# The last stage of an attention and LoRA kernel on eight cores: ScalarE scales the other entry, VectorE's difference is dropped, GpSimd waits for the weights, and the written-out orders of all engines change

## The chip, the cores and the metric

The kernel runs on one Trainium2 chip, on all 8 cores, with no exchange between them. The metric is the device time in microseconds of the slowest core. A time in the traces is counted from the core's first instruction.

## What is computed

```python
xn = layernorm(x)                            # x: (2, 2048, 2048) = (entry n, channel c, position l)
q = transpose(xn, (2, 0, 1))                 # per position l: two rows of 2048 channels
prob = softmax(einsum('lnc,lmc->lnm', q, q) / sqrt(c))      # 2 x 2 per position
s = xn + transpose(einsum('lnm,lmc->lnc', prob, q), (1, 2, 0))
base = einsum('bsd,od->bso', xn, W_base) + b_base
w = sparsemax(einsum('bsd,ed->bse', xn, W_router) + b_router)            # 8 experts
expert = einsum('bser,bse,ero->bso', einsum('bsd,edr->bser', xn, lora_A), w, lora_B)  # rank 16
out = x + s * silu(base + expert)
```

With two entries the attention is, for entry 0, y0 + p (y1 - y0) with one weight p for each position, and for entry 1 the same with y0 and y1 exchanged. So two weights for each position are all that the softmax gives. s is twice y plus such a difference; the kernel makes half of s and puts the factor 2 into the product with the gate.

## The kernel before

**Split.** A core owns 512 of the 2048 channels in both entries (1024 rows, eight tiles of 128 rows, tiles 0 to 7) and half of the positions as outputs (8 blocks `ob` of 128). The dots of the softmax run over all channels, so each core also reads the other 24 tiles; tiles 2p and 2p + 1 are the two entries of pair p. A tile comes as `xo` (the core's own half of the positions, `load_own`, a ring of 10) and `xr` (the rest, `load_rest`, a ring of 5), 512 KB each.

**Stages.** Statistics of each tile on VectorE (`stats`) or, for seven tiles, on ScalarE (`row_sums`, `row_squares`); factors on GpSimd (`factors`, `pair_factors`); the own tiles are normalised and turned by TensorE (`transposes`), and split into two f16 parts (`tile_hi` on ScalarE, `tile_lo` on VectorE). `hidden(t)` makes the router's and LoRA's products of a tile, `mix(tb)` the sparsemax and `mixed_transposes(tb)` turns its result. Weights W come by blocks into a raw ring of 2 (`load_w`), are scaled by a power of two found from their sum of squares, and split (`weights_hi` on ScalarE, `weights_lo` on VectorE, a ring of 3 blocks). That sum is made by `squares(b, h)` on ScalarE for each half of the block; `total(b)` on TensorE (a few columns) sums over partitions, and `block_scale(b)` on VectorE makes the scale. `base(f, k0, k1)` is the main product of group f = 0 to 15 (a block ob and a half tb of the 1024 rows): three f16 matmuls of 512 columns for each k, 16 steps of k; `lora(f)` adds three more and ends the group; `gate(f)` on ScalarE applies silu to it. Group 15 is done in two halves.

**The dots.** For each pair, ScalarE's `entry0(p)` and VectorE's `products(p)` give products and differences, ScalarE's `diff_squared(p)` the squares; GpSimd's `fold(r)` adds those of two pairs, in two instructions (n = 0 waits for products, n = 1 for the squares), and TensorE's `reduce(r)` sums them into one bank, r = 0 to 7. A slot of `xo` comes free for the next `load_own` with a fold or a reduce. After reduce(7) come `dots_copy` (ScalarE), `dots` (TensorE turns them), `weights_of_entries` on VectorE with `exponentials` on ScalarE, which end in `hp`, a column of weights for each entry and block.

**Last stage**, for each f: `put_together(f)` on GpSimd adds the two f16 parts into y (a ring of 8 slots, freed by `store`), VectorE's `difference(f)` takes y1 - y0, `half_s(f)` adds hp times the difference to each entry, `times_gate(f)` multiplies by the gate, and `add_x(f)` (on GpSimd for 11 groups, on VectorE for the rest) adds x, which `load_xt(f)` brings. `store(f)` writes the group.

**What sets the order.** Each engine runs a list of calls written out by hand, strictly in this order: the lists of SyncE (which issues every DMA), GpSimd, ScalarE, VectorE and TensorE. Semaphores tie them together. A call that waits stops all that stands behind it in its list. These lines matter:

```python
total(b):       pe.wait_ge(s_ssq, 3 * (b - GRAMS + 1))         # after squares(b, 1) on ScalarE
reduce(r):      pe.wait_ge(s_fold, 2 * r + n + 1)              # n = 0, 1
load_own(t):    before = t - XRING                             # ring of 10
                if before // 2 % 2 == 0: sp.wait_ge(s_fold, 2 * (before // 4) + before % 2 + 1)
                else:                    sp.wait_ge(s_red, before // 4 + 1)
load_w(b, h):   sp.wait_ge(s_wlo, ...)                         # the half of W b - 2 is split
put_together(f): f == 0: pool.wait_ge(s_red, 8); f >= 8: pool.wait_ge(s_st[f % 8], ...)
```

## Time and profile before

| | |
|---|---|
| time, median of 3 runs | 266.22 us (263.92 to 266.87) |
| the profiled execution | 265.18 us |
| its span on the slowest core (core 2) | 263.4 us |
| spans of the 8 cores | 255.7, 261.5, 263.4, 258.9, 262.8, 257.7, 262.1, 255.7 us |
| busy on core 2 | TensorE 238.7 (91%), VectorE 229.0 (87%), ScalarE 155.4 (59%), GpSimd 128.2 (49%) |
| HBM read, written | 47.78 MB, 4.19 MB; 197 GB/s over the span |
| DMA by slices of 6.6 us | nine tenths or more from the second slice on to 145 us, but for six in 79 to 86; eight, six and seven in 145 to 165, nine to 178, then four and less |
| a load of x_nat, from issue to landing | 10.3 (own) and 11.6 us (rest), median |

The span runs from the first to the last instruction of a core; the time of the execution has 1.8 us more around it. A share of busy time is a mean over the whole span; what a stage waits for is read in the views in order of time. The profile is of one execution on its slowest core; rows of other cores say so.

### The profile page before, as it was taken

Reading aid. Unit: us, or ns where it says so; the run is one execution under the profiler, and the core shown is the slowest. Engines: PE = TensorE matmul, PEld = TensorE weight load, DVE = VectorE, ACT = ScalarE, POOL = GpSimd, SP = SyncE. Lnnn points to the kernel's source line nnn. Section 1 sums busy time; section 2 is a strip of 40 time slices with the busy share of each in tenths; the row PEclk is TensorE's granted clock in tenths of the full one; section 3 lists DMA queues with packets and bytes.
Section 4 is the critical chain, followed back from the end, with each engine's and each line's share of the span. In section 5 each row is a group of like instructions: output and inputs, shape, how many; then the busy total and the mean of one; then the engine's idle time right before and its main releaser. Section 6 shows DMA issues by size and latency. Waiting matters only on the chain.

```text
span 263.4 us, 4501 instructions; the slowest of 8 cores (255.7 to 263.4 us)
## 1 busy us (share of the span) xinstructions
PE 238.7 (91%) x1567; PEld 140.3 (53%) x1567; DVE 229.0 (87%) x396; ACT 155.4 (59%) x258; POOL 128.2 (49%) x227
## 2 busy tenths in 40 slices
PE   0488899999999999799999999999579999999992
PEld 0267788989785654344434443443234444444681
DVE  0699999999899989879999896949675899999996
ACT  1038399398799996787979788197594410110100
POOL 2330022269404743707851987167485864585740
PEclk9999999999999999999999999999959999999999
DMA  5999999999996999999999867994203013918523
GB/s 97 290 272 332 236 258 272 209 187 326 260 142 130 281 174 289 277 230 300 259 185 278 246 159 208 165 338 177 80 0 99 23 60 73 303 66 254 176 106 122
DMA packets 17302, 52.27 MB, mean 198 GB/s; under 512 B 2176, under 2 KB 2688, under 8 KB 17280
## 3 DMA queue, kind: packets, MB, share of 16 engines
q1 hardware_dynamic: 17280, 51.99, 72.8%
q8 instruction: 13, 0.21, 0.4%
q14 instruction: 9, 0.07, 0.1%
HBM read 47.78 MB, written 4.19 MB: 197 GB/s over the span
## 4 chain that ended last, share of the span: by engine, by line
DVE 51%; DMA 15%; issue 9%; DVEq 8%; ACT 6%; POOL 4%; PE 4%; SPq 1%; POOLq 0%; ACTq 0%
DVE bn L847 13%; DMA xr<-x_nat 13%; DVE xo L1025 8%; DVE yt_lo L924 5%; DVEq L849 4%; DVE xo L1017 4%; DVE w_lo L914 4%; DMA xo<-x_nat 3%; ACT xo L661 2%; DVE xo L1011 2%; DVE xo L1004 2%; DVE mv L850 2%; ACT junk L624 2%; POOL rsq L478 1%; DVE xo L1002 1%
## 5 line engine op out<-in xcount | busy, mean ns | idle before, releaser
L1384 PE MATMUL z<-yt_lo,w_hi 128*128 128x512 f16 (+2 forms) x304 | 103.0, 343 | 0.2 <-issue 0.2
L1383 PE MATMUL z<-yt_hi,w_hi 128*128 128x512 f16 (+2 forms) x304 | 103.1, 344 | 0.0
L1385 PE MATMUL z<-yt_hi,w_lo 128*128 128x512 f16 (+2 forms) x304 | 102.9, 343 | 0.0
L504 POOL TENSOR_TENSOR xo<-xo 128x1024 f32<-128x1024 f32 x16 | 40.1, 2522 | 41.3 <-DVE xo L1011 25.2
L1383 PEld LDWEIGHTS z<-yt_hi,w_hi 128*128 128x128 f16 x304 | 30.5, 100 | 27.8 <-issue 4.6
L1385 PEld LDWEIGHTS z<-yt_hi,w_lo 128*128 128x128 f16 x304 | 30.0, 99 | 26.1 <-issue 1.4
L1384 PEld LDWEIGHTS z<-yt_lo,w_hi 128*128 128x128 f16 x304 | 30.0, 99 | 24.8 <-issue 1.6
L847 DVE BATCH_NORM_STATS2 bn<-xo 128x6 f32<-128x512 f32 x50 | 31.4, 671 | 12.1 <-DMA xo<-x_nat 12.1
L677 ACT ACTIVATE g<-z,bias,unscale 128x512 f32<-128x512 f32 (+1 forms) x16 | 11.8, 756 | 41.4 <-PE z L1395 41.4
L847 DVE BATCH_NORM_STATS2 bn<-xr 128x6 f32<-128x512 f32 x50 | 31.9, 679 | 3.6 <-DMA xr<-x_nat 3.6
L474 POOL TENSOR_SCALAR ve<-mv 128x2 f32<-128x2 f32 (+1 forms) x20 | 8.2, 408 | 52.2 <-DVE mv L850 44.1
L645 ACT ACTIVATE yt_hi<-tp 128x512 f16<-128x512 f32 x32 | 17.4, 591 | 19.2 <-PE tp L1259 19.2
L1279 PE MATMUL hb<-a_hl,yt_hi 128*128 128x272 f16 x128 | 23.3, 279 | 1.3 <-issue 1.1
L1025 DVE SCALAR_TENSOR_TENSOR xo<-xo,hp 128x256 f32<-128x256 f32 x32 | 23.9, 785 | 0.0
L514 POOL TENSOR_TENSOR xo<-yt_hi,yt_lo 128x512 f32<-128x512 f16 x16 | 20.4, 1294 | 6.6 <-PE red L1346 3.4
L914 DVE SCALAR_TENSOR_TENSOR w_lo<-w_raw,scale,w_hi 128x1024 f16<-128x1024 f32 (+1 forms) x20 | 22.2, 1130 | 1.2 <-ACT w_hi L607 1.2
L520 POOL TENSOR_TENSOR xo<-xo,xr 128x512 f32<-128x512 f32 x11 | 16.1, 1467 | 14.4 <-DVE xo L1033 9.0
L1281 PE MATMUL hb<-a_hl,yt_lo 128*128 128x136 f16 x128 | 22.8, 223 | 0.0
L607 ACT ACTIVATE w_hi<-w_raw,scale 128x1024 f16<-128x1024 f32 (+1 forms) x20 | 18.9, 966 | 4.7 <-DVE scale L885 4.6
L924 DVE TENSOR_TENSOR yt_lo<-tp,yt_hi 128x512 f16<-128x512 f32 x32 | 20.3, 676 | 0.0
L666 ACT ACTIVATE xo<-xo 128x1024 f32<-128x1024 f32 x16 | 16.5, 1048 | 5.4 <-DVE xo L1011 5.3
L1009 DVE SCALAR_TENSOR_TENSOR xo<-xo,rstd 128x1024 f32<-128x1024 f32 x12 | 17.1, 1421 | 2.7 <-ACT xo L661 2.7
(145 smaller groups left out, 382.6 us busy)
## 6 DMA issues: line engine op xcount, KB each, us to landing
xo<-x_nat SPq DMA_DIRECT2D x32, 512.0 KB, 10.3
xr<-x_nat SPq DMA_DIRECT2D x32, 512.0 KB, 11.6
w_raw<-w_t SPq DMA_DIRECT2D x16, 512.0 KB, 13.7
xr<-x_t SPq DMA_DIRECT2D x16, 256.0 KB, 4.2
out_t<-xo SPq DMA_DIRECT2D x15, 256.0 KB, 3.0
g<-a_t SPq DMA_DIRECT2D x2, 512.0 KB, 11.6
b_pre<-lora_b SPq DMA_DIRECT2D x1, 320.0 KB, 10.9
out_t<-xo SPq DMA_DIRECT2D x2, 128.0 KB, 1.9
```

Source lines behind the costliest of these rows:

```text
L504: q.tensor_tensor(second, second, first, ALU.add).then_inc(s_fold, 1)
L514: q.tensor_tensor(final(f)[1], yt_hi[:, ob, tokens(tb)], yt_lo[:, ob, tokens(tb)], ALU.add)\
L607: a(w_hi[:, b % WRING, part], w_raw[:, b % RAWRING, part], ACT.Copy, scale=scale[:, 2 + b:3 + b])\
L847: v.bn_stats(bn[:, slot, c, :], chunks(t, CH)[c])
L914: v.scalar_tensor_tensor(out=w_lo[:, b % WRING, part], in0=w_raw[:, b % RAWRING, part], scalar=one, in1=w_hi[:, b % WRING, part], op0=ALU. ...
L924: v.tensor_tensor(yt_lo[part], tp[i % TPBANKS][:, :].rearrange("p (k r) -> p k r", k=4), yt_hi[part], ALU.subtract).then_inc(s_lo, 1)
L1025: v.scalar_tensor_tensor(out=y, in0=d, scalar=hp[:, n * OB + ob:n * OB + ob + 1], in1=y, op0=ALU.mult, op1=ALU.add).then_inc(s_s, 1)
L1279: mm(hb[:, 0:2 * AUG], yt_hi[:, k, t * P:(t + 1) * P], a_hl[:, k, :, :].rearrange("p h r -> p (h r)"), start=(k == 0), stop=False)
L1281: last = mm(hb[:, 0:AUG], yt_lo[:, k, t * P:(t + 1) * P], a_hl[:, k, 0, :], start=False, stop=(k == KB - 1))
L1383: mm(out, w_hi[:, w, ks], yt_hi[:, k, cols], start=(k == 0 and (start == 0 or f == GROUPS - 1)), stop=False)
L1384: mm(out, w_hi[:, w, ks], yt_lo[:, k, cols], start=False, stop=False)
L1385: mm(out, w_lo[:, w, ks], yt_hi[:, k, cols], start=False, stop=False)
```

## The change

ScalarE gets `other_parts(f)`: for each entry n it writes hp times the other entry's y into a second half of the slot (128 x 512 in place of the 128 x 256 of the difference). `difference(f)` is gone. `half_s(f)` now multiplies y by `hq` = 1 - hp and adds the part, two instructions as before. `hp` has the same sign for both entries and raises the new semaphore `s_hp`; ScalarE's first other_parts and GpSimd's put_together(2) wait for it. All five lists are written in another order. The calls themselves are otherwise the same.

```diff
-            return xr[...], slot[:, 0:CH], slot[:, CH:CH + CH // 2]
+            return xr[...], slot[:, 0:CH], slot[:, CH:2 * CH]
 def put_together(f):
+                if f == 2:
+                    pool.wait_ge(s_hp, 1)
+            def other_parts(f):
+                ob, tb = groups[f]
+                if f == 0:
+                    act.wait_ge(s_hp, 1)
+                act.wait_ge(s_y, f + 1)
+                y, parts = entries(final(f)[1]), entries(final(f)[2])
+                for n in range(2):
+                    a(parts[n], y[1 - n], ACT.Copy, scale=hp[:, n * OB + ob:n * OB + ob + 1]).then_inc(s_part, 1)
 weights_of_entries, its end:
-                v.tensor_scalar(hp[:, 0:OB], arg[:, 0:OB], 0.5, None, ALU.mult)
-                v.tensor_scalar(hp[:, OB:2 * OB], arg[:, OB:2 * OB], -0.5, None, ALU.mult)
+                v.tensor_scalar(hp[:, :], arg[:, :], 0.5, None, ALU.mult).then_inc(s_hp, 1)
+                v.tensor_scalar(hq[:, :], arg[:, :], -0.5, 1.0, ALU.mult, ALU.add)
-            def difference(f):
-                dve.wait_ge(s_y, f + 1)
-                v.tensor_tensor(final(f)[2]..., y1, y0, ALU.subtract).then_inc(s_diff, 1)
 half_s(f), for n, y:
-                dve.wait_ge(s_diff, f + 1)
-                    v.scalar_tensor_tensor(out=y, in0=d, scalar=hp[...], in1=y, op0=ALU.mult, op1=ALU.add)
+                dve.wait_ge(s_part, 2 * f + 2)
+                    v.scalar_tensor_tensor(out=y, in0=y, scalar=hq[...], in1=parts[n], op0=ALU.mult, op1=ALU.add)
```

The orders, where the prediction speaks of them (before, then after):

```
TensorE  before: ... hidden(4) reduce(0) ... base(2,4,8) hidden(6) base(2,8,10) total(3) base(2,10,16) reduce(1) lora(2)
                 hidden(7) base(3,0,16) base(4,0,2) total(4) reduce(2) mixed_transposes(1) base(4,2,6) lora(3)
                 base(4,6,16) lora(4) ... base(7,0,10) total(5) base(7,10,14) reduce(4) base(7,14,16) lora(7)
                 base(8,0,2) reduce(5) ... base(9,0,16) reduce(6) lora(9) base(10,0,4) total(6) base(10,4,8) total(7)
                 base(10,8,14) reduce(7) base(10,14,16) dots lora(10) base(11,0,16) ...
TensorE  after:  ... transposes(4,3) hidden(3) reduce(0) ... hidden(6) base(2,2,4) total(3) ... base(2,4,10) hidden(7)
                 reduce(1) base(2,10,16) lora(2) base(3,0,4) mixed_transposes(1) base(3,4,16) base(4,0,2) total(4)
                 base(4,2,6) lora(3) base(4,6,16) reduce(2) lora(4) ... base(7,0,4) total(5) base(7,4,16) lora(7)
                 base(8,0,2) reduce(4) ... base(9,0,10) reduce(5) base(9,10,16) lora(9) reduce(6) base(10,0,12)
                 total(6) base(10,12,16) lora(10) reduce(7) base(11,0,2) dots base(11,2,8) total(7) base(11,8,16) ...
ScalarE  before: ... row_sums(23) entry0(10) row_squares(23) ... squares(6,0) gate(7) entry0(14) squares(6,1)
                 entry0(15) squares(7,0) diff_squared(14) squares(7,1) weights_hi(6,0) diff_squared(15)
                 weights_hi(6,1) weights_hi(7,0) weights_hi(7,1) dots_copy gate(8) exponentials gate(9) gate(10) ...
ScalarE  after:  ... row_sums(23) row_squares(23) ... gate(7) gate(8) squares(6,0) entry0(14) entry0(15) squares(6,1)
                 diff_squared(14) diff_squared(15) squares(7,0) weights_hi(6,0) weights_hi(6,1) dots_copy squares(7,1)
                 exponentials other_parts(0) gate(9) other_parts(1) weights_hi(7,0) other_parts(2) (3)
                 weights_hi(7,1) other_parts(4) to (8) gate(10) (11) (12) other_parts(9) (10) gate(13)
                 other_parts(11) to (15) gate(14) gate(15,0) gate(15,1)
VectorE  before: ... products(4) (5) ... stats(15) mix(1) mixed_lo(1) products(6) ... stats(31,0) stats(31,1)
                 weights_lo(5,1) products(14) (15) block_scale(6) weights_lo(6,0) block_scale(7) weights_lo(6,1)
                 weights_lo(7,0) weights_of_entries ...
VectorE  after:  ... stats(13,0) mix(1) ... stats(15) mixed_lo(1) products(4) (5) (6) ... weights_lo(5,0) (5,1)
                 stats(29,0) ... stats(31,1) products(14) (15) block_scale(6) weights_lo(6,0) (6,1)
                 weights_of_entries half_s(0) block_scale(7) times_gate(0) ... half_s(5) weights_lo(7,0) ...
SyncE    before: ... load_own(4) load_vectors load_w(2,.) ... load_own(13) load_rest(11) (12) load_w(4,0) ...
                 load_own(17) (18) (19) load_rest(20) load_own(20) load_rest(21) load_own(21) (22) (23)
                 load_rest(22) (23) ... load_w(7,1) load_xt(0) ...
SyncE    after:  ... load_own(7) load_vectors ... load_own(13) load_w(4,0) (4,1) load_rest(10) ... load_own(17)
                 load_rest(17) to (21) load_own(18) to (22) load_rest(22) (23) load_own(23) load_w(5,0) (5,1) ...
GpSimd: pair_factors(7) goes ahead of fold(2); in the last stage put_together and add_x alternate in another order.
```

## Rows read from the trace of the kernel before

**Rows 1.** The cores: span from first to last instruction, mean granted TensorE clock.

```profile
core 0: 255.7 us, clock 0.998
...
core 2: 263.4 us, clock 0.987
```

**Rows 2.** Core 2 in stretches: busy us (instructions) per engine, clock, DMA share, GB/s.

```profile
core 2: us, PE busy (x) PEld busy (x) DVE busy (x) ACT busy (x) POOL busy (x), PEclk, DMA share, GB/s
80.00:84.00 4.00, 4.00 (x22) 2.12 (x21) 3.92 (x6) 3.86 (x8) 1.29 (x1) 1.00 0.50 124
110.00:135.00 25.00, 23.63 (x116) 10.45 (x113) 22.60 (x45) 21.99 (x37) 12.97 (x24) 1.00 0.96 251
148.00:160.00 12.00, 12.00 (x64) 5.08 (x64) 11.18 (x15) 11.08 (x22) 10.75 (x5) 1.00 0.60 182
230.00:250.00 20.00, 20.00 (x108) 10.39 (x107) 20.00 (x23) 1.55 (x2) 13.88 (x11) 1.00 0.51 165
```

**Rows 3.** TensorE of core 2 in order of time: start, us, what, idle before.

```profile
182.66 0.38 PE L1383 MATMUL z<-yt_hi,w_hi 128*128 128x512 f16 x1
...
187.76 0.38 PE L1385 MATMUL z<-yt_hi,w_lo 128*128 128x512 f16 x1
192.38 0.56 PE L1327 MATMUL hb<-ssq,ones 128*128 128x3 f32 x2 [4.24 <-ACT junk_b L598]
...
194.03 0.63 PE L1383 MATMUL z<-yt_hi,w_hi 128*128 128x512 f16 x1
...
199.56 1.06 PE L1346 MATMUL red<-xo,ones 128*32 128x512 f32 x8
```

**Rows 4.** TensorE of cores 3 and 5 in the 16 us around that wait.

```profile
core 3: us, PE busy (x), PEclk, DMA share, GB/s
...
184.00:200.00 16.00, 13.91 (x63) 0.89 0.15 49
...
core 5: us, PE busy (x), PEclk, DMA share, GB/s
...
184.00:200.00 16.00, 14.46 (x70) 1.00 0.16 49
```

**Rows 5.** ScalarE of core 2 in order of time, ahead of total(7).

```profile
187.72 1.24 ACT L661 ACTIVATE xo<-xo,off,rstd 128x1024 f32<-128x1024 f32 x1 [2.75 <-POOL off L493]
...
190.85 1.04 ACT L595 ACTIVATE junk<-w_raw 128x1024 bf16<-128x1024 f32 x1
...
193.32 1.04 ACT L666 ACTIVATE xo<-xo 128x1024 f32<-128x1024 f32 x1
```

**Rows 6.** GpSimd of core 2: fold(0), then the two halves of fold(7).

```profile
58.89 4.69 POOL L504 TENSOR_TENSOR xo<-xo 128x1024 f32<-128x1024 f32 x2
...
191.71 2.35 POOL L504 TENSOR_TENSOR xo<-xo 128x1024 f32<-128x1024 f32 x1 [4.03 <-DVE xo L1011]
194.44 2.92 POOL L504 TENSOR_TENSOR xo<-xo 128x1024 f32<-128x1024 f32 x1 [0.37 <-ACT xo L666]
```

**Rows 7.** SyncE's queue of core 2 in order of time: the loads 26 and on.

```profile
150.64 7.18 SPq L275 DMA_DIRECT2D xo<-x_nat  x5
```

**Rows 8.** VectorE of core 2 from the dots to the weights hp.

```profile
202.50 0.17 DVE L978 TENSOR_SCALAR dsb<-tp 128x16 f32<-128x16 f32 x1 [2.59 <-PE tp L1355]
...
203.18 0.97 DVE L983 TENSOR_SCALAR ex<-arg 128x16 f32<-128x16 f32 x1
...
208.50 0.16 DVE L994 TENSOR_SCALAR hp<-arg 128x8 f32<-128x8 f32 x1
```

**Rows 9.** Groups of core 2, shapes apart: count, busy us, mean ns, idle before.

```profile
L1025 DVE SCALAR_TENSOR_TENSOR xo<-xo,hp 128x256 f32<-128x256 f32 x32 | 23.9, 785 | 0.0
...
L1033 DVE SCALAR_TENSOR_TENSOR xo<-xo,g 128x512 f32<-128x512 f32 x15 | 13.1, 871 | 0.0
...
L1017 DVE TENSOR_TENSOR xo<-xo 128x256 f32<-128x256 f32 x16 | 11.4, 711 | 0.1
```

**Rows 10.** The end of core 2: ScalarE's last gate, then VectorE's last four instructions.

```profile
258.31 0.56 ACT L677 ACTIVATE g<-tp,bias,unscale 128x256 f32<-128x256 f32 x1 [5.00 <-PE tp L1395]
...
259.45 0.75 DVE L1033 SCALAR_TENSOR_TENSOR xo<-xo,g 128x256 f32<-128x256 f32 x2
260.12 0.75 DVE L1041 TENSOR_TENSOR xo<-xo,xr 128x256 f32<-128x256 f32 x2
```

More of the change, by code:

```diff
@@ L360, in _ @@
             load_own(13)
+            load_w(4, 0)
+            load_w(4, 1)
+            load_rest(10)
             load_rest(11)
             load_rest(12)
-            load_w(4, 0)
             load_rest(13)
             load_rest(14)
+            load_rest(15)
             load_own(14)
             load_own(15)
-            load_w(4, 1)
+            load_rest(16)
             load_own(16)
-            load_rest(15)
-            load_rest(16)
+            load_own(17)
             load_rest(17)
@@ L401, in _ @@
             load_rest(30)
+            load_own(30)
             load_own(31)
@@ L782, in _ @@
             weights_hi(4, 1)
-            gate(3)
+            entry0(8)
             gate(4)
-            entry0(8)
             entry0(9)
+            gate(5)
+            entry0(10)
             row_sums(23)
-            entry0(10)
             row_squares(23)
+            squares(5, 0)
+            squares(5, 1)
             diff_squared(8)
             diff_squared(9)
-            gate(5)
+            diff_squared(10)
             entry0(11)
-            diff_squared(10)
-            squares(5, 0)
-            squares(5, 1)
+            weights_hi(5, 0)
             row_sums(25)
+            weights_hi(5, 1)
             diff_squared(11)
+            gate(6)
             row_squares(25)
-            weights_hi(5, 0)
-            gate(6)
-            weights_hi(5, 1)
             entry0(12)
@@ L808, in _ @@
             row_squares(28)
+            gate(7)
+            gate(8)
             squares(6, 0)
-            gate(7)
             entry0(14)
+            entry0(15)
             squares(6, 1)
-            entry0(15)
+            diff_squared(14)
+            diff_squared(15)
             squares(7, 0)
-            diff_squared(14)
+            weights_hi(6, 0)
+            weights_hi(6, 1)
+            dots_copy()
             squares(7, 1)
-            weights_hi(6, 0)
-            diff_squared(15)
-            weights_hi(6, 1)
+            exponentials()
+            other_parts(0)
+            gate(9)
+            other_parts(1)
             weights_hi(7, 0)
+            other_parts(2)
+            other_parts(3)
             weights_hi(7, 1)
-            dots_copy()
-            gate(8)
-            exponentials()
-            gate(9)
+            other_parts(4)
+            other_parts(5)
+            other_parts(6)
+            other_parts(7)
+            other_parts(8)
             gate(10)
@@ L828, in _ @@
             gate(12)
+            other_parts(9)
+            other_parts(10)
             gate(13)
+            other_parts(11)
+            other_parts(12)
+            other_parts(13)
+            other_parts(14)
+            other_parts(15)
             gate(14)
@@ L1101, in _ @@
             stats(7, 0)
+            stats(7, 1)
             tile_lo(4, 3)
@@ L1104, in _ @@
             tile_lo(5, 1)
-            stats(7, 1)
             mix(0)
@@ L1136, in _ @@
             stats(15, 1)
-            mix(1)
             mixed_lo(1)
+            products(4)
+            products(5)
             products(6)
             block_scale(4)
+            stats(17, 0)
             products(7)
-            stats(17, 0)
             stats(17, 1)
@@ L1446, in _ @@
             hidden(3)
-            transposes(4, 3)
-            base(0, 14, 16, half=1)
-            base(1, 0, 2, half=1)
+            reduce(0)
             transposes(5, 0)
             transposes(5, 1)
-            base(1, 2, 6, half=1)
+            base(1, 4, 8, half=1)
+            hidden(4)
             transposes(5, 2)
+            base(1, 8, 12, half=1)
             transposes(5, 3)
-            base(1, 6, 12, half=1)
-            hidden(4)
-            reduce(0)
             mixed_transposes(0)
-            base(1, 12, 14, half=1)
+            base(1, 12, 16, half=1)
@@ L1460, in _ @@
             transposes(6, 0)
             transposes(6, 1)
+            transposes(6, 2)
             hidden(5)
-            transposes(6, 2)
             transposes(6, 3)
-            base(1, 14, 16, half=1)
-            base(2, 0, 2)
             transposes(7, 0)
             transposes(7, 1)
+            base(2, 0, 2)
+            hidden(6)
+            base(2, 2, 4)
+            total(3)
             transposes(7, 2)
-            base(2, 2, 4)
+            transposes(7, 3)
             lora(0)
@@ L1472, in _ @@
             lora(1)
-            transposes(7, 3)
-            base(2, 4, 8)
-            hidden(6)
-            base(2, 8, 10)
-            total(3)
+            base(2, 4, 10)
+            hidden(7)
+            reduce(1)
             base(2, 10, 16)
-            reduce(1)
             lora(2)
-            hidden(7)
-            base(3, 0, 16)
+            base(3, 0, 4)
+            mixed_transposes(1)
+            base(3, 4, 16)
             base(4, 0, 2)
             total(4)
-            reduce(2)
@@ L1489, in _ @@
             base(4, 6, 16)
+            reduce(2)
             lora(4)
-            base(5, 0, 14)
+            base(5, 0, 8)
             reduce(3)
-            base(5, 14, 16)
+            base(5, 8, 16)
             lora(5)
```

299 lines of the change are left out of this document (141 added, 158 removed).

## The prediction

> **What bounds the kernel now.** I read the cores first, then core 2 in stretches, then each engine in order of time around the places that the stretches point to. The cores [rows 1] are far apart for one program: 255.7 us on core 0, 263.4 us on core 2, and the slowest sets the time. The reader is to see that the difference is in one place. In core 2's stretches [rows 2] TensorE is busy all the time in the stretches shown but one (23.63 of 25 us). In order of time [rows 3] it stops once more after 187.76 + 0.22, for 4.24 us, in front of the tiny matmuls of total(7), and afterwards a 512-column matmul starts only every 0.43 us (0.63 us long instead of 0.38), where it is 0.216 us otherwise. So the granted clock went to the lower of its two levels (1.2 instead of 2.4 GHz) for about 13 matmuls, some 2.7 us lost. 4.2 + 2.7 = 6.9 us is most of the 7.7 us between core 2 and core 0. Cores 3 and 5 [rows 4] scale it: 16 - 13.91 = 2.1 us idle with mean clock 0.89, that is 16 x 0.22 = 3.5 us at half speed, 1.8 us lost; 16 - 14.46 = 1.5 us idle with no loss. So a wait under about 1.5 us costs itself, one above 2 us nearly twice that.
>
> What makes total(7) wait is ScalarE's queue [rows 5]: squares(7, 1) at 190.85 stands behind entry0(15) at 187.72, which itself waited 2.75 us for GpSimd's factors of the last pair of rows. In the last stage VectorE is busy without a gap (20.00 of 20 us in 230 to 250 [rows 2]). But TensorE is too, and the end hangs on both: the last gate ends at 258.87 and VectorE comes to times_gate(15) at 259.45 [rows 10]. VectorE alone is late by a hair.
>
> **The totals of W 6 and 7.** A step of k (three 512-column matmuls) takes 0.648 us: from 182.66 to 187.98 are eight of them and total(6) of 0.13 [rows 3]. total(6) moves from after 4 steps of base(10) to after 12, 5.2 us later, at 190.4; squares(6, 1), now behind entry0(15), ends by 187.72 + 1.13 + 1.15 + 0.4 = 190.4. That is a tie and I take zero, with up to 1 us above. total(7) moves behind reduce(7) and dots, into base(11). squares(7, 1) goes behind dots_copy, 3.9 + 1.3 + 0.6 us of TensorE's work ahead of total(7), against 0.6 + 1.15 + 0.4 us of ScalarE's; covered, and uncovered it would cost as the old wait did. W 6 is wanted only in base(12), 10 us on, W 7 in base(14).
>
> **What is late next: reduce(7).** It stood behind 14 steps of base(10) and a stop; now it stands behind 16 steps and lora(10) (0.65) without one. TensorE reaches it at 182.66 + 10.37 + 0.13 + 0.65 = 193.8. It needs both halves of fold(7): today 191.71 to 194.06 and 194.44 to 197.36 [rows 6]. entry0(15), products(15) and with them the first half stay where they are. diff_squared(15) ran at 193.32 [rows 5] behind a weights_hi; it now stands ahead of the weights, so the second half starts at 194.1 and ends between 196.4 and 197.0; I take 196.8. The first half of reduce(7) (0.5 us) runs meanwhile. TensorE thus idles 0.3 + 2.2 = 2.5 us, and reduce(7) ends at 197.3 instead of 199.56 + 1.06 = 200.6: -3.3 us. Of what follows, two steps and lora(10) are already done and total(7) comes behind: -1.3 - 0.65 + 0.13 = -1.8 us. The idle time is just above core 3's, so I add its loss of clock behind the stop, +1.8 us (bounds: 0, as core 5, and 2.7, as core 2).
>
> **The last stage.** Removed: 16 differences, 11.4 us of VectorE [rows 9]. The two half_s keep their form (two tensors read, one written), so their 785 ns stay. ScalarE gets 32 copies of 256 columns. The trace has no such copy; a gate of that size takes 0.56 us [rows 10], so at most 18 us on an engine that is busy 1.55 of 20 us [rows 2], and per group 1.1 us where VectorE takes 2 x 0.785 + 0.87 = 2.4. GpSimd's put_together(2) waits for hp. Behind it stand all further put_togethers and add_x; other_parts(2) waits for them, but a put_together is shorter than VectorE's 2.4 us per group. The small instructions that make hp last from 202.50 to 208.66, with single ones at 0.97 us where the like take 0.16 [rows 8]: GpSimd is at work beside them. The wait clears that away, 3 us at most. All this comes off a chain that has slack as soon as TensorE sets the end: hp after reduce(7) + 8 us = 205.3 at worst (as now), then 51.8 us of VectorE less 11.4, that is 40.4, gives 246. The new order in ScalarE holds it up: other_parts(11) to (15) stand behind gate(13), whose sums are ready 22 us before TensorE's end, about 233; 5 groups x 2.4 us and two add_x end at 247, TensorE at 255. So of the last stage only the hair is won: times_gate(15, 1) starts 0.1 us after the gate instead of at 259.8, -0.85 us.
>
> Here the Trainium skill speaks against more. It says (SBUF — State Buffer, "Who interferes with whom") that a VectorE instruction with two inputs in SBUF and a GpSimd instruction that reads SBUF exclude each other, whichever is first, and that ScalarE waits for no one. The 0.97 us row agrees in kind. By that rule the new half_s collides as before, and VectorE's chain shortens by the differences alone; the sum would be the same, as it ends on TensorE.
>
> **Other steps moved.** mix(1) goes ahead of four stats and hidden(7) ahead of base(2, 10): the 1.4 us that TensorE lacks in 110 to 135 [rows 2] go. reduce(0) moves from behind hidden(4) to behind hidden(3), and fold(0) runs until 58.89 + 4.69 = 63.6 [rows 6]; TensorE would come there near 61.8, a new stop of 1.3 us after its own first half. The two cancel, and before reduce(7) they only change how long it idles. In SyncE's queue, load_w(4, .) comes earlier and can fill the half-idle DMA of 80 to 84 (share 0.50, 2 us) [rows 2]. load_own(18) to (21) go behind five load_rest, and reduce(2), which frees 20 and 21, is 9 us later. Loads 26 to 30 are issued from 150.64 on [rows 7] with DMA at 0.60 in 148 to 160, 4.8 us unused [rows 2]; 26 and 27 may come some us earlier, as row_squares(23) no longer has an entry0 ahead of it (1.1 us), but 28 and 29 wait for reduce(4), two steps and a lora later in TensorE's order. weights_lo(5, .) leaves the chain behind the last rows (1.2 us). I take nothing for all of it, bounds -3 and +4 us. load_vectors moves behind load_own(7), cover: the mixing is 20 us away. The start (warm-up, grams) is another order of the same work: 0, bounds 1 us either way.
>
> **Sum, on core 2.** -3.3 - 1.8 + 1.8 - 0.85 = -4.2 us. The profiled execution took 265.18 us for a span of 263.4; it becomes 261.0. The median of the runs shown, 266.22, is 1.0 above it, so 262.0 us, -1.6%. Core 0 has no stop to lose: it wins the tail only, to about 254, and doesn't set the time.
>
> **Rivals.**
> Reduce(7) finds its folds ready: the last rows land 3 us earlier, or TensorE comes 1.4 us later. For it: the unused DMA time. TensorE then reaches reduce(7) at 193.8, ends it at 194.8: another 2.5 + 1.8 us off, 257.7.
> The stop only moves: fold(7) ends as now at 197.4 and the clock stays low as in core 2, or loads come 1 us later: -2.7 - 1.8 + 2.7 - 0.85 = -2.6, 263.6. For it: the chain from the last landing to fold(7) is hardly touched.
> Slower: the starved loads. Own 18 to 21 are issued up to 11 us later (behind fold(2), which waits for products(5), now behind the mixing), while the page's slices show DMA full there, and every us that the last rows land later lies before reduce(7), which no longer has a wait elsewhere to hide in. It decides from 4.2 + 2.7 = 7 us of delay: 269 us and above. Against it: the loads behind them wait for later folds in any case and a load takes 10.3 us in the median from issue to landing, so a queue stands ahead of it and covers part of a gap.
> VectorE or ScalarE binds at the end, other_parts sitting behind a gate: needs 8 us more than worked out above; 264 to 268.
>
> **Chances.** Forecast 0.42; folds ready 0.2; stop moved 0.2; loads starve 0.13; last stage binds 0.05. 1%, about what a measurement of this kernel tells from no change, is 2.7 us. Faster by over 1% (under 263.6): 0.42 less a tail, with 0.2 and half of the third, 0.65; within 1% 0.2; slower 0.15. The range goes from the ready folds to the near end of the starved loads: 257.3 to 266.8.
>
> **What would show it.** No wait at total(7) and one of 2 to 3 us at reduce(7), at a fold; the clock row behind it; no L1017 and ScalarE copies well under 0.56 us; small instructions of hp at 0.15 to 0.3 us; VectorE idle before the last gates and a tail of 4.3 us from TensorE's last matmul to the end; DMA in 104 to 120 still above 0.9. It is wrong if the last rows land much later than now, if TensorE stops earlier (reduce(0), base(6) at W 3's second half), or if another core than those with the stop becomes the slowest.

## The result, and the profile after

| | before | after |
|---|---|---|
| time, median | 265.49 us (263.92 to 266.87, 4 runs) | 262.55 us (262.09 to 263.77, 4 runs) |
| the profiled execution, span of its slowest core | 265.18, 263.4 us (core 2) | 262.09, 260.3 us (core 3) |
| busy on that core: TensorE, VectorE, ScalarE, GpSimd | 238.7, 229.0, 155.4, 128.2 us | 239.1, 225.6, 169.1, 137.5 us |

The ratio is 0.9887, 95% interval 0.9849 to 0.9924: 1.1% faster. In some executions the cores of one die run at a lower granted clock and the time is some per cent longer; ratios and intervals, here and below, leave these out. The forecast was 262.0 us, 4.2 us less than the 266.22 us that stood there. The time is met within 0.6 us; the gain is 2.9 us of the 4.2, in part because a fourth run brought the median before down to 265.49 us. As a ratio the forecast is 0.984, just outside the interval. The way to the number is not the one forecast either, as the rest shows.

The cores after; core 2, the slowest before [rows 1], has come down by 5.6 us, and core 3, 258.9 us before, is now the slowest:

```profile
core 2: 257.8 us, clock 1.000
core 3: 260.3 us, clock 0.997
```

TensorE of core 3 around reduce(7), in order of time (start, us, what, idle before). There is no stop at total(7) as in [rows 3]; there is one at reduce(7), for a fold, and behind it a matmul takes 0.38 us: the clock stays at its upper level.

```profile
195.85 0.38 PE L1404 MATMUL z<-hwt_hi,b_lo 128*128 128x512 f16 x1
196.36 1.05 PE L1355 MATMUL red<-xo,ones 128*32 128x512 f32 x4
198.68 1.05 PE L1355 MATMUL red<-xo,ones 128*32 128x512 f32 x4 [1.27 <-POOL xo L506]
199.67 0.39 PE L1392 MATMUL z<-yt_hi,w_hi 128*128 128x512 f16 x1
199.90 0.38 PE L1393 MATMUL z<-yt_lo,w_hi 128*128 128x512 f16 x1
```

```profile
193.96 4.67 POOL L506 TENSOR_TENSOR xo<-xo 128x1024 f32<-128x1024 f32 x2 [4.03 <-DVE xo L1041]
```

The idle column says 1.27 us. The starts say more: from 195.85 + 0.22 to 199.67 are 3.6 us, where a reduce without a stop takes 1.1, so 2.5 us are lost. But only 1.3 us of that, and 0.2 in front of the first half, is TensorE standing still. The other 1.0 us is work: all eight matmuls of a reduce, side by side in four column groups (128x32 each), take 1.00 us from the first start to the next matmul, and so does a half alone (198.68 to 199.67). Split by a wait, the two halves take 2.0 us. The kernel before, core 2, where reduce(7) did not wait, starts this one behind the 199.56 of [rows 3]:

```profile
200.55 0.39 PE L1383 MATMUL z<-yt_hi,w_hi 128*128 128x512 f16 x1
```

Core 2 after has the same picture (193.2 to 196.82).

What TensorE of core 3 waited for, in us, times, longest. The 0.8 us of the second row that are not at reduce(7) are at reduce(2), at 122.59. The rows below it lie in the first 36 us but for the last; the same core had other waits there before, as long in sum (2.9 us):

```profile
PE red L1373 <- DVE mv L880: 10.7, 1, 10.7
PE red L1355 <- POOL xo L506: 2.1, 2, 1.3
PE z L1392 <- DVE yt_lo L954: 1.2, 1, 1.2
PE hb L1336 <- DVE junk_g L884: 0.8, 1, 0.8
PE tp L1268 <- DVE yt_lo L954: 0.5, 1, 0.5
PE hb L1324 <- DVE junk_g L884: 0.4, 1, 0.4
PE z L1392 <- DVE w_lo L944: 0.2, 1, 0.2
```

The weights: the small instructions are short now, as against 0.97 us in [rows 8], and hq is done 3.1 us after the first of them starts (hp 6.2 before). Then VectorE waits 0.9 us for ScalarE's first part.

```profile
202.00 0.16 DVE L1008 TENSOR_SCALAR dsb<-tp 128x16 f32<-128x16 f32 x1
...
203.26 0.17 DVE L1013 TENSOR_SCALAR ex<-arg 128x16 f32<-128x16 f32 x1
...
204.89 0.17 DVE L1024 TENSOR_SCALAR hq<-arg 128x16 f32<-128x16 f32 x1
205.96 1.83 DVE L1050 SCALAR_TENSOR_TENSOR xo<-xo,hq 128x256 f32<-128x256 f32 x2 [0.90 <-ACT xo L692]
```

The groups of core 3 that answer to [rows 9] (count, busy us, mean ns, idle before). The difference's row is gone. But half_s went from 785 to 957 ns and times_gate from 871 to 1119:

```profile
L1050 DVE SCALAR_TENSOR_TENSOR xo<-xo,hq 128x256 f32<-128x256 f32 x32 | 29.4, 957 | 0.9 <-ACT xo L692 0.9
...
L1058 DVE SCALAR_TENSOR_TENSOR xo<-xo,g 128x512 f32<-128x512 f32 x15 | 16.8, 1119 | 0.3
...
L692 ACT ACTIVATE xo<-xo,hp 128x256 f32<-128x256 f32 x32 | 14.0, 498 | 14.4 <-POOL xo L518 13.3 <-DVE hp L1023 1.1
```

And the end of core 3, ScalarE's last gate, then VectorE, as [rows 10]. VectorE is still busy without a gap and still late by a hair: it comes to times_gate(15) at 256.40, the gate ended at 256.18.

```profile
255.62 0.56 ACT L681 ACTIVATE g<-tp,bias,unscale 128x256 f32<-128x256 f32 x1 [3.56 <-PE tp L1404]
```

```profile
256.40 0.75 DVE L1058 SCALAR_TENSOR_TENSOR xo<-xo,g 128x256 f32<-128x256 f32 x2
257.07 0.75 DVE L1066 TENSOR_TENSOR xo<-xo,xr 128x256 f32<-128x256 f32 x2
```

To compare kernels I cut each core's span into three: its first matmul, the path (from there to the start of lora(15, half=1), the last three matmuls) and the tail behind that. Of the profiled executions, mean of 8 cores, and in brackets the slowest core:

| kernel | first matmul | path | tail |
|---|---|---|---|
| before | 10.0 (10.5) | 243.6 (247.3) | 6.1 (5.6) |
| after | 10.2 (10.7) | 242.5 (244.4) | 5.3 (5.2) |
| e1 orders alone | 10.2 (10.7) | 242.1 (244.2) | 10.2 (10.2) |
| e2 arithmetic alone | 10.1 (11.5) | 244.1 (246.6) | 4.9 (4.8) |
| e3 late orders alone | 10.5 (11.1) | 241.1 (244.9) | 9.8 (10.2) |
| e4 late orders and arithmetic | 10.2 (11.0) | 240.3 (241.5) | 5.2 (5.3) |
| e5 reduce(7) late | 10.2 (10.8) | 240.1 (243.4) | 7.5 (7.5) |
| e6 no wait for hp | 9.9 (10.5) | 243.1 (246.5) | 5.7 (5.7) |
| e7 GpSimd light | 10.0 (10.8) | 242.8 (245.2) | 4.8 (4.8) |
| e8 orders alone, GpSimd light | 10.1 (10.6) | 242.4 (245.4) | 4.8 (4.7) |
| e9 adds on VectorE | 10.0 (11.1) | 241.3 (243.5) | 4.8 (4.8) |
| e10 e9 and reduce(7) late | 10.2 (10.5) | 241.2 (243.4) | 4.8 (4.8) |
| e11 products early | 10.1 (10.7) | 244.6 (246.9) | 5.3 (5.2) |
| e12 fold(2) early | 10.3 (11.0) | 245.0 (246.6) | 5.3 (5.2) |

The first matmul varies from 8.8 to 11.5 us between cores, another core each time, and the slowest core is one that began later than the mean: up to 1.4 us of a span are that. Each row is one execution, so of two rows the mean paths can be compared to about 0.5 us (the five kernels with the changed order of TensorE, after, e1, e6, e7 and e8, lie between 242.1 and 243.1). A tail of 4.8 us is the least: in the kernels that have it VectorE waits for the last gate. What lies above it is VectorE behind TensorE.

### The profile page after: what moved, and what is told of

It reads as the page before. It is cut to its first block, busy times and chain, and to the rows that moved or that the text cites. A ratio compares the mean times of both kernels' runs of the same rounds, so it can differ in the third digit from the quotient of the medians.

```text
span 260.3 us, 4518 instructions; the slowest of 8 cores (254.7 to 260.3 us)
## 1 busy us (share of the span) xinstructions
PE 239.1 (92%) x1567; PEld 140.5 (54%) x1567; DVE 225.6 (87%) x380; ACT 169.1 (65%) x290; POOL 137.5 (53%) x227
## 4 chain that ended last, share of the span: by engine, by line
DVE 34%; PE 20%; DMA 18%; issue 9%; ACT 8%; POOL 4%; DVEq 4%; SPq 2%; ACTq 0%; POOLq 0%
DMA xo<-x_nat 18%; DVE xo L1050 10%; DVE bn L877 6%; PE hb L1288 4%; DVE w_lo L944 4%; PE tp L1268 4%; DVE xo L1041 3%; PE z L1392 3%; DVE xo L1039 3%; PE z L1393 3%; PE z L1394 3%; PE hb L1290 2%; ACT junk L640 2%; DVEq L879 2%; DVE xo L1058 2%
## 5 line engine op out<-in xcount | busy, mean ns | idle before, releaser
L1392 PE MATMUL z<-yt_hi,w_hi 128*128 128x512 f16 (+2 forms) x304 | 101.9, 340 | 1.5 <-DVE yt_lo L954 1.2
L1393 PE MATMUL z<-yt_lo,w_hi 128*128 128x512 f16 (+2 forms) x304 | 101.9, 340 | 0.0
L506 POOL TENSOR_TENSOR xo<-xo 128x1024 f32<-128x1024 f32 x16 | 39.3, 2473 | 29.3 <-DVE xo L1034 17.4
L476 POOL TENSOR_SCALAR ve<-mv 128x2 f32<-128x2 f32 (+1 forms) x20 | 6.2, 311 | 58.0 <-DVE mv L880 45.5
L1050 DVE SCALAR_TENSOR_TENSOR xo<-xo,hq 128x256 f32<-128x256 f32 x32 | 29.4, 957 | 0.9 <-ACT xo L692 0.9
L944 DVE SCALAR_TENSOR_TENSOR w_lo<-w_raw,scale,w_hi 128x1024 f16<-128x1024 f32 (+1 forms) x20 | 23.2, 1173 | 2.6 <-ACT w_hi L611 2.6
L518 POOL TENSOR_TENSOR xo<-yt_hi,yt_lo 128x512 f32<-128x512 f16 x16 | 22.3, 1417 | 3.8 <-DVE hp L1023 2.0
L692 ACT ACTIVATE xo<-xo,hp 128x256 f32<-128x256 f32 x32 | 14.0, 498 | 14.4 <-POOL xo L518 13.3
L665 ACT ACTIVATE xo<-xo,off,rstd 128x1024 f32<-128x1024 f32 x12 | 14.6, 1232 | 11.6 <-POOL off L495 11.6
## 6 DMA issues: line engine op xcount, KB each, us to landing
xr<-x_nat SPq DMA_DIRECT2D x32, 512.0 KB, 10.6
```

The source lines that it names most:

```text
L506: q.tensor_tensor(second, second, first, ALU.add).then_inc(s_fold, 1)
L518: q.tensor_tensor(final(f)[1], yt_hi[:, ob, tokens(tb)], yt_lo[:, ob, tokens(tb)], ALU.add)\
L944: v.scalar_tensor_tensor(out=w_lo[:, b % WRING, part], in0=w_raw[:, b % RAWRING, part], scalar=one, in1=w_hi[:, b % WRING, part], op0=ALU. ...
L1050: v.scalar_tensor_tensor(out=y, in0=y, scalar=hq[:, n * OB + ob:n * OB + ob + 1], in1=parts[n], op0=ALU.mult, op1=ALU.add).then_inc(s_s, 1)
L1392: mm(out, w_hi[:, w, ks], yt_hi[:, k, cols], start=(k == 0 and (start == 0 or f == GROUPS - 1)), stop=False)
L1393: mm(out, w_hi[:, w, ks], yt_lo[:, k, cols], start=False, stop=False)
```

## The experiments

In each, "before" is the kernel before, run beside it on the same chip (medians 266.07 to 266.45 us).

**Taking the change apart (e1 to e4).** e1 has all five new lists with the old arithmetic, and GpSimd does not wait for hp:

```diff
+            difference(0)
             half_s(0)
             block_scale(7)
+            difference(1)
             times_gate(0)
...
-            other_parts(0)
```

> All five lists in the changed kernel's order, the arithmetic of before (VectorE's difference kept, no ScalarE part, no wait for hp). Theory A, TensorE's list is what the change wins by: no stop at total(7), 1.3 to 2 us at reduce(7), and the difference costs at most the tail: 0.5 to 1 us above the changed kernel, 262.8 to 263.8 us. Rival B, the last stage binds: from hp on VectorE has 50.6 us of work without idle time on core 3 of the changed kernel and TensorE 50.4, so with 16 differences more VectorE ends 4 us or more behind the last gate: 265.5 us and above, no gain over before.

Measured: 267.9 us, ratio 1.0079 [1.0047, 1.0112]. Theory A, which was the prediction's, falls: the orders alone lose. TensorE's path is that of the changed kernel, 242.1; the tail is 10.2 us. The end of core 3, whose last three matmuls start at 255.0:

```profile
261.27 0.75 DVE L1033 SCALAR_TENSOR_TENSOR xo<-xo,g 128x256 f32<-128x256 f32 x2
261.94 0.75 DVE L1041 TENSOR_TENSOR xo<-xo,xr 128x256 f32<-128x256 f32 x2
```

VectorE gets there 5 us late. Its stretch from hp (208.66) to the end (262.69) is 54.0 us.

e2 is the reverse: the old lists with other_parts at the places in ScalarE's list that they have in the changed kernel, GpSimd's wait for hp, and no difference.

> The lists of before, with only the arithmetic changed (no difference, ScalarE's parts, hq, GpSimd's wait for hp). Theory A: the stop of up to 4.2 us at total(7) stays with its half clock, the tail loses at most 0.9 us: 264.6 to 265.5 us. Rival B, VectorE's chain sets the end of the kernel before: it loses 3 us of small instructions and some of the 11.4 us of differences, and the time falls to 262 to 263 us without any change of order.

Measured: 264.85 us, ratio 0.9964 [0.9932, 0.9996]. As theory A said. The stop at total(7) is there, and now VectorE waits for the last gate, 3.0 us on the slowest core:

```profile
259.35 0.43 DVE L1058 SCALAR_TENSOR_TENSOR xo<-xo,g 128x256 f32<-128x256 f32 x1 [3.02 <-ACT g L681]
```

So in the kernel before both sides bound: take VectorE's load away and TensorE's stop holds the end; take the stop away and VectorE holds it. Below, "the arithmetic" is the new form of half_s together with the wait for hp. e3 and e4 do this with the new order only from lora(9) on (TensorE from base(10), ScalarE from squares(6, 0), VectorE from products(14), GpSimd from put_together(0), SyncE from load_w(6, 0)), without and with the arithmetic.

> The kernel before up to lora(9) (and on the other engines up to the last rows, product 13, row_squares(28), the last loads of rows), then the changed kernel's order, with the arithmetic of before. Theory A, the move of the totals alone: the stop at total(7) goes, reduce(7) stops TensorE for 1 to 2.5 us: 262 to 263 us. Rival B, without the lighter last stage nothing is won: VectorE ends behind the last gate by 3 us or more, 265 to 266 us.

> The changed kernel, but with the lists of before up to the same place. Theory A, the early lists of the changed kernel cost (hidden(0) 0.7 us later on core 0, new waits of 1.2 us at base(0) and 0.8 us at total(0), a wait at reduce(2) and 0.5 us at W 3): 1 to 2 us faster than the changed kernel, 260.5 to 261.5 us. Rival: the early order is worth nothing or gains, because what is lost early is idle time at reduce(7) otherwise: 262.5 us or more.

Measured: e3 266.71 us, 1.0039 [1.0007, 1.0070]; e4 261.57 us, 0.9844 [0.9796, 0.9893]. B holds for e3 (path 241.1, the shortest so far, and a tail of 9.8). e4 is the changed kernel without its early lists. By the times it is not shown to be faster, as the intervals overlap; its path is 2.2 us shorter in the mean.

**Is it VectorE against GpSimd? (e7, e8)** In the last stage of the changed kernel (core 3) the same VectorE instruction comes in two lengths, and the long ones lie beside GpSimd:

```profile
237.49 0.87 DVE L1050 SCALAR_TENSOR_TENSOR xo<-xo,hq 128x256 f32<-128x256 f32 x2
...
238.88 0.68 DVE L1058 SCALAR_TENSOR_TENSOR xo<-xo,g 128x512 f32<-128x512 f32 x1
239.49 1.88 DVE L1050 SCALAR_TENSOR_TENSOR xo<-xo,hq 128x256 f32<-128x256 f32 x2
241.40 1.53 DVE L1058 SCALAR_TENSOR_TENSOR xo<-xo,g 128x512 f32<-128x512 f32 x1
242.85 2.66 DVE L1050 SCALAR_TENSOR_TENSOR xo<-xo,hq 128x256 f32<-128x256 f32 x2
```

```profile
239.64 1.44 POOL L524 TENSOR_TENSOR xo<-xo,xr 128x512 f32<-128x512 f32 x1 [4.62 <-DVE xo L1058]
241.04 4.18 POOL L518 TENSOR_TENSOR xo<-yt_hi,yt_lo 128x512 f32<-128x512 f16 x3
```

A pair of half_s takes 0.87 us alone, 1.88 beside one GpSimd instruction and 2.66 beside two; times_gate 0.68 and 1.53. That is 0.85 to 1.0 us for each GpSimd instruction. e7 and e8 cut GpSimd's additions to 64 of 512 columns (the rest of y, and of x in the groups that GpSimd adds, is left out), in the changed kernel and in e1:

```diff
+                w = slice(0, 64 if f >= 2 else CH)
-                q.tensor_tensor(final(f)[1], yt_hi[...], yt_lo[...], ALU.add)
+                q.tensor_tensor(final(f)[1][:, w], yt_hi[...][:, w], yt_lo[...][:, w], ALU.add)
 add_x:
-                q.tensor_tensor(final(f)[1], final(f)[1], final(f)[0], ALU.add)
+                q.tensor_tensor(final(f)[1][:, 0:64], final(f)[1][:, 0:64], final(f)[0][:, 0:64], ALU.add)
```

> The changed kernel with GpSimd's additions in the last stage cut to 64 of 512 columns (put_together from group 2 on and all of its add_x; the rest of the columns is left out). Theory C: the pair of half_s falls to 0.87 us and times_gate to 0.68 us everywhere, VectorE gets 10 us or more of slack, but TensorE ends as before, so only 0.3 to 0.7 us are won on the slowest core: 261.7 to 262.3 us, with VectorE waiting for the last gates. Rival D: VectorE's slow pace comes of something else (ScalarE's copies beside it), and the pair of half_s stays near 1.9 us.

> The kernel with the new orders and the old arithmetic (267.9 us), with GpSimd's additions cut in the same way. Theory C: VectorE's chain bound there by its collisions with GpSimd; without them the tail behind the last matmul falls from 10 us to 5 and the time to 262 to 263 us, that of the changed kernel, although all 16 differences are still made. Rival: the differences themselves (16 x 0.34 us alone) bind: 265 us or more.

Measured: e7 263.34 us, 0.9910 [0.9882, 0.9939]; e8 261.87 us, 0.9861 [0.9834, 0.9888], both with a tail of 4.8. e8 decides: with all 16 differences in place and the new orders, the 5 us of tail are gone, and the time is the changed kernel's within the intervals. Its half_s take 496 ns, as in e7, against 818 ns in e1, and from dsb to hp it takes 3.1 us although nothing waits for hp (6.7 in e1). In e7 VectorE waits 5 us for the last gate, for a tail only 0.5 us shorter. The time expected, 261.7 to 262.3 us, was missed: it did not fall, the path being 0.8 us longer on the slowest core, which is within what paths differ from run to run. The half_s of e7:

```profile
L1052 DVE SCALAR_TENSOR_TENSOR xo<-xo,hq 128x256 f32<-128x256 f32 x32 | 14.6, 496 | 8.6 <-ACT xo L694 8.6
```

**The wait for hp (e6)** and **reduce(7) four steps later (e5)**, both in the changed kernel:

```diff
e6:
-                if f == 2:
-                    pool.wait_ge(s_hp, 1)
e5:
-            reduce(7)
-            base(11, 0, 2)
+            base(11, 0, 4)
+            reduce(7)
+            base(11, 4, 6)
             dots()
-            base(11, 2, 8)
+            base(11, 6, 12)
             total(7)
-            base(11, 8, 16)
+            base(11, 12, 16)
```

> The changed kernel without GpSimd's wait for hp. Theory C: the small instructions ahead of hp go back from 2.9 us to some 6 us, but six put_togethers of 1.3 us leave the last stage, where each holds VectorE up by about 1 us: the two cancel, within 1 us of the changed kernel (261.5 to 263.5 us). Rival: the wait is what pays, and hp 3 us later makes the time 265 us or more.

> The changed kernel with reduce(7) 4 steps of k later (into base(11), 2.6 us of work), so that TensorE finds both folds done. Theory C, in the changed kernel the end hangs on VectorE's chain from the dots to the last add (52.8 us without a gap on core 3, behind the last gate by 0.2 to 0.5 us) and on TensorE alike: TensorE saves its 1.3 us of waiting, but the dots come about 1.3 us later and VectorE ends that much later: 262.5 to 264 us, no gain or a loss of up to 1 us against the changed kernel. Rival A, TensorE alone sets the end: 1.3 us less, 261.2 us.

Measured: e6 264.22 us, 0.9940 [0.9910, 0.9971]; e5 263.09 us, 0.9892 [0.9852, 0.9932]. Without the wait, from dsb to hq takes 6.75 us in place of 3.1, and VectorE's stretch from there to the end 50.1 in place of 52.8: the wait gives 3.7 and takes 2.8 back, as five put_togethers (2 to 6) move into the stretch. The 1 us of balance is what e6 loses in these stretches. Its time is 1.4 us above the changed kernel's by the ratios and above the range expected, but the intervals overlap, so the time alone does not show that the wait pays. The small instruction before hp is slow again:

```profile
209.04 1.03 DVE L1021 TENSOR_SCALAR hp<-arg 128x16 f32<-128x16 f32 x1
```

e5 took the stop at reduce(7) away (path 240.1, -2.4 us in the mean) and gave all of it back in the tail (7.5, +2.3): the dots come later and VectorE's 52.7 us start later. Theory C, both ends bind at once, holds.

**What would pay (e9, e10).** If each add_x costs VectorE 0.9 us when GpSimd does it and 0.60 when VectorE does, it belongs on VectorE. Both on e4; e10 has reduce(7) moved as in e5 besides:

```diff
-    pool_adds = [0, 1, 2, 3, 4, 5, 6, 9, 10, 11, 12]
+    pool_adds = []
 VectorE, one or two groups behind:
             half_s(2)
+            add_x(0)
             times_gate(2)
```

> The kernel of early lists as before and late lists and arithmetic as changed (e4, 261.6 us), with all add_x on VectorE instead of 11 of them on GpSimd. Theory C: a GpSimd instruction in the last stage holds VectorE up by about 0.93 us (half_s pair 1.88 instead of 0.87, times_gate 1.53 instead of 0.68), an add_x of its own costs VectorE 0.60; so VectorE's stretch from hp to the end shrinks by 11 x 0.33 = 3.6 us to about 49 us, and VectorE waits for the last gate; TensorE ends as before: 0.2 to 0.6 us faster than e4, 261.0 to 261.4 us. Rival: VectorE is full and takes 11 x 0.6 = 6.6 us more: 265 us and above.

> e9 with reduce(7) 4 steps of k later. Theory C: with slack in VectorE's chain the later dots cost nothing, and TensorE saves the 1.2 to 1.3 us that it still waits at reduce(7) on the slow cores of e4: 260.0 to 260.6 us. Rival: the wait was not on the path, or the dots are: as e9 or slower.

Measured: e9 261.27 us, 0.9821 [0.9770, 0.9872]; e10 260.40 us, 0.9799 [0.9753, 0.9846], the fastest, below both kernels (its interval ends where the changed kernel's begins). Both as expected in size; but between e4, e9 and e10 the intervals overlap, so what each step adds to e4 is not shown by the times. The trace is plainer: VectorE does 11 instructions more and has 4.5 us to spare (slowest core of e9), half_s at 700 ns.

```profile
L1039 DVE SCALAR_TENSOR_TENSOR xo<-xo,hq 128x256 f32<-128x256 f32 x32 | 21.2, 700 | 0.9 <-ACT xo L681 0.9
```

```profile
255.84 0.42 DVE L1047 SCALAR_TENSOR_TENSOR xo<-xo,g 128x256 f32<-128x256 f32 x1 [4.54 <-ACT g L670]
```

In e10 the wait at reduce(7) is gone, but on cores 1 and 7 TensorE waits 1.6 us for a gate behind it, which stands in ScalarE's list behind the later exponentials.

**Where the early lists lose (e11, e12).** The profiles say where. Counted from the first matmul, mean of 8 cores: own 18 is issued at 95.2 us before and 107.0 after, and the last rows land at 165.6 and 169.8. That holds in all kernels: 165.2 to 166.4 in the six with the old early lists (before, e2, e3, e4, e9, e10), 169.1 to 169.8 in the six with the new ones (after, e1, e5 to e8). Among those with the late lists of the change and reduce(7) in its place, TensorE comes to reduce(7) at 184.1 in the mean with either (e3, e4, e9; after, e1, e6, e7, e8), but fold(7) ends at 183.9 with the old early lists and 186.0 with the new, and the paths are 240.9 and 242.6 us. So the early lists cost some 1.7 us, and it shows at fold(7), behind the late loads, not in TensorE's own order. With reduce(7) four steps later, where TensorE no longer waits for the fold, the kernel with the new early lists has no longer path (e5 240.1, e10 241.2).

What holds the loads? In the changed kernel fold(2) ends 13 us later than before in the mean. GpSimd of core 3, changed kernel, then of core 4 of e4:

```profile
110.07 0.21 POOL L476 TENSOR_SCALAR ve<-mv 128x2 f32<-128x2 f32 x1 [5.42 <-DVE mv L880]
...
115.80 1.11 POOL L495 TENSOR_TENSOR off<-mr 128x1 f32<-128x1 f32 x1
116.87 2.36 POOL L506 TENSOR_TENSOR xo<-xo 128x1024 f32<-128x1024 f32 x1
119.40 3.13 POOL L506 TENSOR_TENSOR xo<-xo 128x1024 f32<-128x1024 f32 x1 [0.18 <-ACT xo L670]
```

```profile
102.54 4.68 POOL L506 TENSOR_TENSOR xo<-xo 128x1024 f32<-128x1024 f32 x2
```

and SyncE's queue, the same two. The L277 row is own 18 and on in the changed kernel; in e4 it is own 17 to 19, with own 18 at 106.2:

```profile
101.91 15.95 SPq L285 DMA_DIRECT2D xr<-x_nat  x5
119.25 8.52 SPq L277 DMA_DIRECT2D xo<-x_nat  x5
```

```profile
104.45 3.15 SPq L277 DMA_DIRECT2D xo<-x_nat  x3
```

e11 put entry0(4), (5) and products(4), (5) back ahead of the mixing; e12 also this:

```diff
 GpSimd:
-            pair_factors(7)
             fold(2)
+            pair_factors(7)
 ScalarE: diff_squared(4), diff_squared(5) ahead of row_sums(16)
```

> The changed kernel with entry0(4), (5) and products(4), (5) back ahead of the second mixing's squares and lists, as before. Theory E: behind the mixing they hold fold(2) until 122.5 us on core 3, the loads of own 18 to 22 are issued at 119 instead of 105 us, and the last rows and fold(7) come 2.6 us late; with them back fold(2) ends 5 us or more earlier, fold(7) 1 to 3 us earlier, the waits at reduce(2) and reduce(7) go or shrink: 261.0 to 262.3 us, 0.3 to 1.5 us faster than the changed kernel. Rival: the lost 2 us sit in the start (warm-up, grams, base(0)) and in W's lists; then the time is that of the changed kernel, 263 us.

> e11 showed that products early alone leave fold(2) where it was (117.5 us): in the changed lists GpSimd's pair_factors(7), whose rows land at 110 us and whose small instructions run until 116.9 us, stands ahead of it. Here fold(2) is back ahead of pair_factors(7) as well, and diff_squared(4), (5) ahead of row_sums(16). Theory E: fold(2) ends at 110 to 114 us instead of 122, own 18 to 22 are issued at 107 to 112 instead of 119 us, fold(7) comes 2 to 3 us earlier against the first matmul, the waits at reduce(2) and reduce(7) go: 261 to 263 us, 2 us or more faster than e11 (264.9). Rival F, the loads are limited elsewhere (DMA full, or the row_sums of later tiles hold the ring of the rest): fold(7) stays, 264.5 us or more.

Measured: e11 264.88 us, 0.9958 [0.9922, 0.9994]; e12 265.38 us, 0.9966 [0.9941, 0.9991]. Both slower than the changed kernel (e11's interval just touches its); theory E misses, and e11 is slower than its rival allowed too. e11 left fold(2) at 117.5 (core 1), because pair_factors(7) stands ahead of it. e12 did bring fold(2) forward, to 110.86 on core 2, and own 18 is still issued at 117.87: five load_rest stand ahead of it in SyncE's list, the last of which waits for row_squares(16), done at 117.4.

```profile
110.86 4.67 POOL L506 TENSOR_TENSOR xo<-xo 128x1024 f32<-128x1024 f32 x2 [5.73 <-DVE xo L1041]
```

```profile
102.37 15.46 SPq L285 DMA_DIRECT2D xr<-x_nat  x5
117.87 9.22 SPq L277 DMA_DIRECT2D xo<-x_nat  x5
```

So at least two locks hold own 18 at almost the same time (106.7 us behind the first matmul in the mean of e12, 107.0 in the changed kernel), and opening one shows nothing. e11 and e12 also added delays of their own: the later mixing, for which TensorE waits 1.4 us for hwt_lo and 2.3 us for w_lo on core 2 of e12, and load_rest(19), issued 5 us later than in the changed kernel; the last rows land 1.2 and 1.7 us later, fold(7) ends 2.1 and 2.4 us later. That the locks cost the time is thus argued from the traces; no run here opened both.

## Why the prediction was right, and where its steps missed

1. The stop at total(7), 4.2 + 2.7 us: gone on every core. Core 2's path fell from 247.3 to 242.2, by 5.1 us, which is what the terms -3.3 and -1.8 add up to without the clock's +1.8. Right. total(6), the tie, waited 0.2 us on core 3.
2. Reduce(7): "TensorE thus idles 2.5 us", its fold at 196.8, its end at 197.3. On core 2 the fold ended at 195.8, the loss was 2.5 us, the next matmul began at 196.82. Right in place, and in size by luck: the fold came 1.0 us earlier than forecast and TensorE 0.6 us earlier, while the second half took 1.0 us and not the 0.5 that was forecast, since the halves, split by the wait, no longer run side by side. So TensorE stood still for 1.3 us in one piece and 0.2 ahead of it, not for 2.5. The added 1.8 us of lost clock did not come: granted clock 1.000 on core 2. By the prediction's own scale [rows 4] it should not have, a stop of 1.5 us on core 5 having cost no clock; the step failed as it counted the second half's work as idle time. The scale itself is too sharp above: in the 14 profiled executions, behind the first 40 us, none of 85 stops of 1.0 to 1.8 us had matmuls at the lower level (1.2 GHz) behind it, 11 of 24 stops of 1.8 to 3.0 us had, and all five of 3.2 us and more. Two stops of 2.3 us, the first with the matmuls behind it still at 0.38 us, the second, core 2 of e12, with 0.63 us from 145.46 on:

```profile
190.19 0.35 PE L1336 MATMUL hb<-ssq,ones 128*128 128x3 f32 x2 [2.31 <-ACT junk_b L602]
```

```profile
144.16 0.38 PE L1392 MATMUL z<-yt_hi,w_hi 128*128 128x512 f16 x1 [2.26 <-DVE w_lo L944]
```

3. "All this comes off a chain that has slack as soon as TensorE sets the end", VectorE done at 246 to 247: wrong. On core 2 it comes to times_gate(15) at 253.57, 6.6 us later than 247, though hq was done at 202.2, 3 us earlier than the 205.3 forecast; the 40.4 us from hp to the last add became 52.4. VectorE has no slack after either; on core 3 it works from 205.96 to the last instruction. Three terms were mis-sized. The differences were subtracted at their 711 ns, but alone they cost 0.34 us each from start to start, 5.4 us of the 11.4; the rest was GpSimd's time, which moved into half_s and times_gate (957 and 1119 ns), where "their 785 ns stay" was written. The wait for hp was counted as a gain of 3 us only; it moves five put_togethers into the stretch, 2.8 us (e6). And weights_lo(7, 0), block_scale(7) and 0.9 us of waiting for ScalarE entered it. The stretch from hp to the end went from 52.2 us (core 2 before) to 52.8, and that from the first small instruction (dsb) to the end from 58.4 to 55.8: 2.6 us won of the 14.4 forecast. e1 shows what the step missed altogether: the orders' gain on TensorE is worth nothing without the lighter arithmetic.
4. The tail, -0.85: -0.8 in the mean, -0.4 between the slowest cores, -0.1 on core 2. Near in size in the mean, but by luck: because VectorE kept pace with TensorE, not because it waited.
5. The loads, "I take nothing", -3 to +4: counted from the first matmul, the last rows land 4.2 us later in the mean, and fold(7) ended at 181.7 us on core 7 before and 186.0 after, on core 0 at 181.6 and 183.5; on cores 2 and 4, late before, 186.9 became 185.8 and 187.9 (mean of 8 cores, +1.5). So the term of nothing was wrong, just beyond its bound of 4 on core 7 and at it for the last rows. The starved loads of the third rival are there, with 4.3 us at most where 7 is the point from which they decide, and of the DMA "still above 0.9" in 104 to 120 core 3 shows 0.83. Putting products(5) back ahead of the mixing (e11) freed nothing; ahead of fold(2) stands pair_factors(7), which the section on the change lists and the prediction never priced, and ahead of own 18 the load_rest.
6. The start, 0 with 1 us either way: hidden(0) comes 0.6 us later after the first matmul (14.9 for 14.3), and lora(2), less the 2.8 us of hidden(7) that is now ahead of it, about 1.1 us later (84.6 for 83.5 on core 0). At the bound. The wait at mixing 1 is gone, as forecast; the stop of 1.3 us at reduce(0) did not show, and one of 0.8 us at reduce(2) on core 3 was not forecast.
7. "Core 0 wins the tail only": 255.7 to 254.7, right. The sum was made for core 2 as the slowest; the slowest is now core 3, which had the smaller stop of 2.1 us to lose at total(7) [rows 4], and whose path grew by 1.7 us.

So the total came out 0.6 us from the measured one with luck. Core 2, for which the sum was made, fell by 5.6 us instead of 4.2. The time is now set by core 3, where a clock loss that did not come (1.8) made room for what the early lists cost (some 1.7 us of path). What stays open: which of the early moves carries this cost.

The Trainium skill (SBUF — State Buffer, "Who interferes with whom") says that a VectorE instruction with two inputs in SBUF and a GpSimd instruction that reads SBUF exclude each other. The traces agree: 0.87 against 1.88 us, and 496 ns in e7. The row that the prediction held against it, the small instruction of 0.97 us, has one tensor as input and so is not the case that this rule names; half_s and times_gate are. The prediction wrote that by this rule the sum would be the same. With 0.9 us per GpSimd instruction the rule means instead that GpSimd's additions lengthen the stage whichever two-input instruction of VectorE they meet, and that would have shown the missing slack. The same section says that ScalarE waits for no one; the new copies agree, 495 ns in the mean in e7 and 498 beside GpSimd's whole work.

## What to carry to other kernels

When two engines share a resource, don't subtract a removed instruction at its mean in the profile: take its shortest length, and ask where the other engine's time goes. Read the chain that ended last through the final stage. In the kernel before it went through total(7), reduce(7) at 199.62 us and the dots at 202.02 to VectorE, and from there it stayed on VectorE to the end, but for issue and one short instruction of ScalarE: an engine that holds the chain for 58 us binds, however near the other is, and most of a gain on either alone is given back (e1, e2, e3, e5). And where a transfer waits behind several locks in a strict list, list all of them; the nearest row is often not the one that holds.
